# A DeepFM forward pass: the last field's embedding table kept transposed in SBUF and read by column

## The chip, the cores and the metric

The kernel runs on one core of a Trainium2 chip. The metric is the device time of one execution in microseconds (us). Its engines are named as the profile names them: PE is TensorE (PEld its weight loads), DVE is VectorE, ACT is ScalarE, POOL is GpSimd and SP is SyncE; SPq, ACTq, DVEq and PEldq are the instruction streams that these engines' sequencers work through, DMA issues and register loads included.

## The reference, cut to what matters

16384 samples, 39 fields of 26000 rows each, embeddings of 64, a field-wise linear map (`Wt`), a factorization-machine term, a linear term and an MLP of three layers of 400:

```python
idx = x + OFFSETS[None, :]                       # (16384, 39)
sv = sigmoid(sparse_var * 15.0); sv = where(sv > 0.001, sv, 0)
embed_x = emb_table[idx] * sv                    # (16384, 39, 64)
trans = einsum('bfi,foi->bfo', embed_x, Wt) + bt
sum_f = trans.sum(axis=1)
fm = 0.5 * sum(sum_f * sum_f - (trans * trans).sum(axis=1), axis=-1)
lin = lin_table[idx].sum(axis=1) + lin_bias
h = embed_x.reshape(B, -1)
for W, b, g, be in three layers: h = relu((h @ W + b) * (BN_INV * g) + be)
y = sigmoid(lin + fm + h @ Wout + bout)
```

## The kernel before

The samples are worked in 128 tiles of 128 samples, one sample to a partition. Embedding and linear weight of a table row lie side by side, 65 floats (260 bytes). The 39 fields form 20 pairs, and the pairs form five chunks of four pairs (eight fields; the last chunk, c = 4, has seven). A tile's rows land in one of two slots of `rows`.

Rows come by two ways. POOL gathers one field for all 128 samples with one indirect DMA (L266), field after field. Fields 37 and 38, both in the last chunk, are fetched instead as single rows by the queues of SP and ACT, 64 samples each: `fetch_tile` loads 32 byte offsets into registers (L205) and issues a DMA of 260 bytes for each (L210). The table `HW_FIELDS` says which fields go this way in each of 16 successive tiles (a body): both fields in eleven tiles, field 38 alone in five, 27 in all; POOL gathers what is left. The last three tiles of the program are gathered by POOL alone.

Chunk by chunk PE transposes four pairs into PSUM (L301), DVE multiplies them by the gate into `xT` (`scale_x`, L427), and PE multiplies `xT` by the first layer's weights (L311) and by a gated Gram matrix of `Wt` (L313). DVE then leaves the chunk (`leave`): it sums the quadratic term against the raw rows (L433), sums the linear weights (L439) and writes the indices of the tile after next (L450), which frees the slot's chunk for POOL and, after the last chunk, for the two queues (`gather_ready`). Between the chunks of tile t stand the later layers of tile t - 1: `affine`, `relu` and `finish` on DVE, `transpose_z` and `hidden` (L328) on PE. The order on each engine is the one written in the code; PE and DVE wait for each other at each chunk through semaphores, and POOL, SP and ACT run ahead by at most the two slots. DVE's loop (L604) holds two tiles, PE's (L410) and the queues' (L217) sixteen.

Of the kernel before, what the change touches and what calls it, by code (L numbers as in the profile page):

```python
# [4 lines left out]
F32 = mybir.dt.float32  # L5
# [6 lines left out]
P = 128  # L12
# [19 lines left out]
HW_SHORT = (2, 6, 10, 14, 15)  # L32
HW_FIELDS = tuple((F - 1,) if u in HW_SHORT else (F - 2, F - 1) for u in range(16))
# [8 lines left out]


LIN, TSQ, SSQ, MLP, PARTS = 0, CHUNKS, 2 * CHUNKS, 2 * CHUNKS + 1, 2 * CHUNKS + 2

C_ID, C_COEF, C_END = 0, P, P + PARTS
# [4 lines left out]
def fields_of(c):  # L51

    return range(CF * c, min(CF * (c + 1), F))
# [12 lines left out]
def deepfm_kernel(nc, table, hw_table_37, hw_table_38, rx, rx_hw, field_offsets, consts, gate, w1, wt, bt_col, w2, w3, gain, bias, beta,  # L66
                  wout, scalars, hw_index, out):
# [3 lines left out]
    HW_BYTES = hw_table_38.shape[0] * ROW_BYTES  # L71
    assert TILES % BODY == 0 and BODY % 2 == 0 and BODIES >= 2 and rx_hw.shape[0] == BODIES + 1

    ctx = ExitStack()
    with ctx:
# [6 lines left out]
        def sem(name):  # L82
# [15 lines left out]
        gated_gram = sb("gated_gram", [P, PAIRS, P])  # L98
# [7 lines left out]
        gain_raw = sb("gain_raw", [P, LAYERS, H])  # L106
        bias_raw = sb("bias_raw", [P, LAYERS, H])
# [3 lines left out]
        shift_part = sb("shift_part", [P, LAYERS, H])  # L111
# [27 lines left out]
                    for f, one in ((F - 2, hw_table_37), (F - 1, hw_table_38))}  # L139
# [13 lines left out]
        hw_index_out = sem("hw_index_out")  # L153
        stage_in = [[sem(f"stage_in{q}_{s}") for s in range(STAGES)] for q in range(2)]
# [5 lines left out]
        pads_zeroed = sem("pads_zeroed")  # L160
# [30 lines left out]
        def load_stage(eng, q, body, s):  # L191

            at = (STAGES * q + s) * STAGE_ROWS
            eng.dma_start(stage[q][s][0:1, :], hw_index[bass.ds(body, 1), at:at + STAGE_ROWS]).then_inc(stage_in[q][s], 16)  # L194

        def fetch_tile(eng, name, q, u):
# [4 lines left out]
            for b in range(blocks):  # L201
# [3 lines left out]
                eng.load(regs, stage[q][u // PER_STAGE][0:1, at:at + len(js)])  # L205
# [7 lines left out]
        def fetch_bodies(eng, name, q):  # L213
# [3 lines left out]
            with eng.Fori(0, BODIES - 1) as i:  # L217
                for s in range(STAGES):
# [200 lines left out]
        def _(dve):  # L419
# [180 lines left out]
            for c in range(CHUNKS):  # L600
                scale_x(0, 0, c)
                if c:
                    leave(0, 0, c - 1)
# [105 lines left out]
```

## Time and profile before

| | us |
|---|---|
| three runs, median (lowest to highest) | 6007.77 (6006.58 to 6008.07) |
| the profiled execution | 6006.03 |
| its span, first to last instruction | 6004.2 |

| engine | busy in the profiled execution |
|---|---|
| PE | 4121.9 us, 69% |
| DVE | 1773.3 us, 30% |
| POOL | 4512.7 us, 75% |
| ACT | 1.9 us (its queue's DMA issues and register loads do not count as busy) |

Busy shares count neither DMA issues nor the sequencers' own instructions, so a queue that never rests can show as idle here. POOL's share has a gap of issue time after each gather; the list of waits tells whether anything else stands in that gap.

### The profile page before, as it was taken

How to read it: one execution, taken by the hardware profiler on the slowest of the kernel's cores; microseconds unless marked ns; L12 is line 12 of the kernel's file. 1: busy time of each engine (PE TensorE's matmuls, PEld its weight loads, DVE VectorE, ACT ScalarE, POOL GpSimd, SP SyncE). 2: the span in 40 equal slices, each digit the busy share in tenths (PEclk: the TensorE clock that was granted, in tenths of full speed). 3: DMA queues.
4: the chain of work that ended last, by engine and by line, in shares of the span. 5: the costliest groups of instructions: out<-in, count | busy, mean ns of one | idle time of the engine just before them, and what ended most of it. 6: DMA issues, size and time to landing. Idle time of an engine off the chain costs nothing.

```text
span 6004.2 us, 103979 instructions
## 1 busy us (share of the span) xinstructions
PE 4121.9 (69%) x16012; PEld 2533.4 (42%) x16012; DVE 1773.3 (30%) x5151; ACT 1.9 (0%) x3; POOL 4512.7 (75%) x4784
## 2 busy tenths in 40 slices
PE   4676577665776667766676676767767677677778
PEld 3444344443444344434444344434444444444444
DVE  2232233322332223322232232323323233222223
ACT  0000000000000000000000000000000000000000
POOL 7777777777777777777777777777777777777776
PEclk8888788887888888888888888988888888888889
DMA  4222222222222222222222222222222222222221
GB/s 109 29 29 29 28 30 29 29 29 29 30 29 29 29 29 30 29 29 29 29 29 29 29 29 29 29 29 29 29 29 29 29 29 29 29 29 29 29 29 24
DMA packets 213398, 185.74 MB, mean 31 GB/s; under 512 B 131782, under 2 KB 135590, under 8 KB 212454
## 3 DMA queue, kind: packets, MB, share of 16 engines
q0 software_dynamic: 152960, 159.38, 18.3%
q1 hardware_dynamic: 30740, 12.60, 4.3%
q10 hardware_dynamic: 29028, 7.06, 4.3%
q14 instruction: 523, 4.28, 0.2%
q8 instruction: 147, 2.41, 0.2%
HBM read 178.44 MB, written 0.19 MB: 30 GB/s over the span
## 4 chain that ended last, share of the span: by engine, by line
ACTq 67%; issue 13%; PE 9%; DMA 8%; POOL 1%; DVE 1%; SPq 0%; DVEq 0%; POOLq 0%; ACT 0%
ACTq L210 54%; ACTq L205 13%; DMA rows<-hw_table 8%; PE h_ps L311 4%; PE y_ps L328 3%; POOL rows L266 1%; PE x_ps L301 1%; PE q_ps L313 1%; DVE xT L427 1%; DVE q_ps L433 0%; SPq L245 0%; DMA hw_index<-hw_offset 0%; SPq L246 0%; ACTq L194 0%; DVE index L450 0%
## 5 line engine op out<-in xcount | busy, mean ns | idle before, releaser
L266 POOL DMA_INDIRECT rows<-table,index x4780 | 4512.5, 944 | 1467.2 <-issue 1450.8
L311 PE MATMUL h_ps<-w_sb,xT 128*128 128x465 f32 x5120 | 2507.9, 572 | 205.7 <-DVE xT L427 203.1
L301 PE MATMUL x_ps<-const_sb,rows 128*128 128x128 f32 x2560 | 443.3, 301 | 1658.1 <-DMA rows<-hw_table 1412.6
L427 DVE TENSOR_TENSOR xT<-x_ps,gate_sb 128x512 f32<-128x512 f32 x640 | 442.9, 692 | 3555.5 <-PE x_ps L301 3505.9
L313 PEld LDWEIGHTS q_ps<-wt_sb,xT 128*128 128x128 f32 x5120 | 987.3, 193 | 1048.9 <-issue 1048.9
L301 PEld LDWEIGHTS x_ps<-const_sb,rows 128*128 128x128 f32 x2560 | 323.0, 154 | 1693.3 <-DMA rows<-hw_table 1219.1
L313 PE MATMUL q_ps<-wt_sb,xT 128*128 128x128 f32 x5120 | 994.7, 276 | 0.0
L311 PEld LDWEIGHTS h_ps<-w_sb,xT 128*128 128x128 f32 x5120 | 817.3, 196 | 388.4 <-DVE xT L427 165.1
L328 PE MATMUL y_ps<-w_sb,hT 100*128 100x400 f32 x2048 | 930.3, 609 | 0.6 <-DVE hT L478 0.5
L328 PEld LDWEIGHTS y_ps<-w_sb,hT 100*128 100x128 f32 x2048 | 464.9, 239 | 320.8 <-issue 173.8
L433 DVE SCALAR_TENSOR_TENSOR q_ps<-q_ps,rows 128x512 f32<-128x512 f32 x640 | 441.4, 690 | 0.0
L461 DVE TENSOR_TENSOR y_ps<-y_ps,scale_sb 128x400 f32<-128x400 f32 x256 | 149.2, 583 | 435.6 <-PE y_ps L328 435.6
L478 DVE TENSOR_SCALAR hT<-zT_ps 100x512 f32<-100x512 f32 x256 | 176.9, 691 | 3.1 <-PE zT_ps L321 3.1
L321 PE MATMUL zT_ps<-const_sb,z 128*100 128x128 f32 x1024 | 161.1, 282 | 0.1
L450 DVE TENSOR_TENSOR index<-rx_sb,offsets 128x8 int32<-128x8 f32 (+2 forms) x640 | 109.1, 170 | 147.6 <-DVE parts L439 145.6
L321 PEld LDWEIGHTS zT_ps<-const_sb,z 128*100 128x100 f32 x1024 | 122.1, 133 | 0.7 <-DVE z L463 0.3
L439 DVE TENSOR_REDUCE parts<-rows 128x1 f32<-128x8 f32 x640 | 101.1, 158 | 0.0
L433 DVE DVE_READ_ACCUMULATOR q_ps<-q_ps,rows 128x1 f32 x640 | 90.9, 142 | 0.0
L463 DVE TENSOR_TENSOR z<-h_ps,shift_sb 128x465 f32<-128x465 f32 x128 | 82.3, 643 | 4.4
L461 DVE TENSOR_TENSOR h_ps<-h_ps,scale_sb 128x465 f32<-128x465 f32 x128 | 82.3, 643 | 3.4 <-PE q_ps L313 3.4
L463 DVE TENSOR_TENSOR y_ps<-y_ps,shift_sb 128x400 f32<-128x400 f32 x128 | 74.6, 583 | 4.4
L485 DVE SCALAR_TENSOR_TENSOR y_ps<-y_ps,wout_sb 128x400 f32<-128x400 f32 x128 | 74.5, 582 | 4.4
(61 smaller groups left out, 269.7 us busy)
## 6 DMA issues: line engine op xcount, KB each, us to landing
rows<-hw_table SPq DMA_DIRECT2D x13568, 0.3 KB
rows<-hw_table ACTq DMA_DIRECT2D x13568, 0.3 KB
rows<-table,index POOLq DMA_INDIRECT x4780, 3.5
w_sb<-w SPq DMA_DIRECT2D x5, 928.0 KB, 23.2
rx_sb<-rx SPq DMA_DIRECT2D x1, 2457.0 KB, 23.5
wt_sb<-wt SPq DMA_DIRECT2D x1, 1280.0 KB, 9.2
w_sb<-w ACTq DMA_DIRECT2D x2, 625.0 KB
gain_raw<-gain ACTq DMA_DIRECT2D x1, 600.0 KB, 4.9
```

The costliest lines, as they stand in the source:

```text
L205: eng.load(regs, stage[q][u // PER_STAGE][0:1, at:at + len(js)])
L210: eng.dma_start(rows[p:p + 1, u % 2, f // 2, col:col + EW].bitcast(U8), hw_bytes[f][bass.ds(first, ROW_BYTES)].unsqueeze(0)).then_inc(hw_r ...
L266: pool.indirect_dma_start(rows[:, slot, f // 2, f % 2 * EW:(f % 2 + 1) * EW], None, table, bass.IndirectOffsetOnAxis(ap=index[:, slot, f:f ...
L301: last = nc.tensor.transpose(bank[:, j, :], rows[:, slot, k, 1:1 + 2 * E], identity)
L311: nc.tensor.matmul(h_ps[slot][:, 0:H2], xT[:, buf, j, :], w1_sb[:, k, :], start=(k == 0), stop=(k == PAIRS - 1))
L313: last = nc.tensor.matmul(q_ps[buf][:, j, :], xT[:, buf, j, :], wt_sb[:, k, :], start=True, stop=True)
L321: last = nc.tensor.transpose(zT_ps[0:KH, j, :], z[:, KH * j:KH * (j + 1)], identity)
L328: last = nc.tensor.matmul(y_ps[:, 0:H], hT[:, j, :], w23_sb[:, layer, j, :], start=(j == 0), stop=(j == HK - 1))
L427: nc.vector.tensor_tensor(xT[:, buf, :, :], x_ps[buf][:, :, :], g, ALU.mult).then_inc(xT_ready, 1)
L433: nc.vector.scalar_tensor_tensor(q_ps[buf][:, :, :], q_ps[buf][:, :, :], 1.0, rows[:, slot, CP * c:CP * (c + 1), 1:1 + 2 * E], ALU.mult, A ...
L461: nc.vector.tensor_tensor(ps, ps, scale_sb[:, layer, 0:width], ALU.mult).then_inc(z_scaled, 1)
L478: nc.vector.tensor_scalar(hT[:, :, :], zT_ps[0:KH, :, :], 0.0, None, ALU.max).then_inc(hT_ready, 1)
```

## The change

Field 38 is no longer fetched by row. Its table is stored transposed in SBUF (`col_sb`, 128 partitions by 13000: the first 64 partitions hold the embeddings of indices 0 to 12999, the other 64 those of 13000 to 25999). For each tile DVE loads the 128 column numbers into registers, 16 at a time, and copies one column per sample into `col_rows` (`copy_columns`). A mask with the gate keeps the valid half (`scale_columns`), and the product goes into the fourth pair of the last chunk's `xT` without a transpose; the weights of that pair are doubled so that either half may be the valid one. The linear weight of field 38 is picked by two one-hot matmuls on PE and a masked sum on DVE. SP loads per tile the column numbers (512 bytes) and a broadcast of the keys (128 x 256 floats) from DRAM, where set-up code has put them. Single-row fetches now serve fields 36 and 37, 26 of them in 16 tiles. To make room, three set-up buffers are folded into others.

```diff
-HW_SHORT = (2, 6, 10, 14, 15)
-HW_FIELDS = tuple((F - 1,) if u in HW_SHORT else (F - 2, F - 1) for u in range(16))
+COL_FIELD = F - 1
+HW_SHORT = (2, 5, 8, 11, 14, 15)
+HW_FIELDS = tuple((F - 2,) if u in HW_SHORT else (F - 3, F - 2) for u in range(16))
+COL_GROUP = 16
...
 def fields_of(c):
-    return range(CF * c, min(CF * (c + 1), F))
+    return range(CF * c, min(CF * (c + 1), COL_FIELD))
...
+        def load_columns(eng, q, body, u):
+            if q == SP_Q:
+                t, slot = body * BODY + u, u % 2
+                eng.wait_ge(col_freed, t + 1)
+                eng.dma_start(col_stage[slot][0:1, :], col_index[bass.ds(t, 1), :]).then_inc(col_stage_in[slot], 16)
+                eng.dma_start(keys[slot][:, :, :].rearrange("p k s -> p (k s)"),
+                              col_keys[bass.ds(t, 1), :].to_broadcast([P, 2 * P])).then_inc(keys_in[slot], 16)
...
                         eng.wait_ge(gather_ready, i * (BODY * CHUNKS) + (u + 1) * CHUNKS)
                         eng.sem_inc(fetches_begun, 1)
+                        load_columns(eng, q, i, u)
                         fetch_tile(eng, name, q, u)
...
+            def copy_columns(name, nth, slot, g):
+                if g == 0:
+                    dve.wait_ge(col_stage_in[slot], nth * 16 + 16)
+                    dve.sem_inc(columns_begun, 1)
+                ss = range(COL_GROUP * g, COL_GROUP * (g + 1))
+                regs = [dve.alloc_register(f"{name}_{s}") for s in ss]
+                dve.load(regs, col_stage[slot][0:1, ss[0]:ss[-1] + 1])
+                for s, reg in zip(ss, regs):
+                    at = dve.snap(reg, donate=True, min_val=0, max_val=COLS - 1)
+                    last = nc.vector.tensor_copy(col_rows[:, s:s + 1], col_sb[:, bass.ds(at, 1)])
+                last.then_inc(col_copied, 1)
+            def match_keys(t, nth, slot):
+                dve.wait_ge(keys_in[slot], nth * 16 + 16)
+                for n in range(LO_PASSES):
+                    nc.vector.tensor_scalar(one_hot[:, n, :], keys[slot][:, 0, :], const_sb[:, C_LO + n:C_LO + n + 1], None,
+                                            ALU.is_equal).then_inc(one_hot_ready, 1)
+                nc.vector.tensor_scalar(col_mask[:, :], keys[slot][:, 1, :], const_sb[:, C_HALF:C_HALF + 1],
+                                        gate_sb[:, PAIRS - 1:PAIRS], ALU.is_equal, ALU.mult).then_inc(col_mask_ready, 1)
+                nc.vector.tensor_copy(hi_now[:, slot:slot + 1], hi_all[:, bass.ds(t, 1)]).then_inc(hi_copied, 1)
...
+            def tile(t, nth, slot, next_nth):
                 scale_x(t, slot, 0)
                 leave(t - 1, 1 - slot, CHUNKS - 1)
                 affine_1(t - 1, 1 - slot)
+                copy_columns(name + "c", nth, slot, 2)
                 scale_x(t, slot, 1)
                 leave(t, slot, 0)
+                match_keys(t, nth, slot)
                 relu(t - 1, 0)
+                copy_columns(name + "d", nth, slot, 3)
                 scale_x(t, slot, 2)
                 leave(t, slot, 1)
+                copy_columns(name + "e", nth, slot, 4)
                 affine_2(t - 1)
+                copy_columns(name + "f", nth, slot, 5)
                 scale_x(t, slot, 3)
                 leave(t, slot, 2)
+                copy_columns(name + "g", nth, slot, 6)
                 relu(t - 1, 1)
+                copy_columns(name + "h", nth, slot, 7)
+                scale_columns(t, slot)
                 scale_x(t, slot, 4)
                 leave(t, slot, 3)
+                copy_columns(name + "a", next_nth, 1 - slot, 0)
                 finish(t - 1, 1 - slot)
+                copy_columns(name + "b", next_nth, 1 - slot, 1)
...
+            act.dma_start(col_sb[:, :], col_table).then_inc(col_in, 16)
```

On DVE, in the loop over pairs of tiles, this stands before from the end of `affine_1` to `relu`:

```order
L468 SCALAR_TENSOR_TENSOR z,parts<-z 128x64
L425 REGISTER_ALU
L427 TENSOR_TENSOR xT<-x_ps,gate_sb 128x512
L433 SCALAR_TENSOR_TENSOR q_ps,parts<-q_ps,rows 128x512
L439 TENSOR_REDUCE parts<-rows 128x1
L450 ISA
L450 TENSOR_TENSOR index<-rx_sb,offsets 128x8
L477 ISA
L478 TENSOR_SCALAR hT<-zT_ps 100x512
```

and this in the changed kernel, from the same end of `affine_1` into `match_keys` (the ISA and COPY rows of L513 stand sixteen times; L587 is the former L468, L500 the former L427):

```order
L587 SCALAR_TENSOR_TENSOR z,parts<-z 128x64
L510 TENSOR_LOAD col_stage
L513 ISA
L513 COPY col_rows<-col_sb 128x1
...
L497 REGISTER_ALU
L500 TENSOR_TENSOR xT<-x_ps,gate_sb 128x512
L543 SCALAR_TENSOR_TENSOR q_ps,parts<-q_ps,rows 128x512
L558 TENSOR_REDUCE parts<-rows 128x1
L569 ISA
L569 TENSOR_TENSOR index<-rx_sb,offsets 128x8
L518 ISA
L520 TENSOR_SCALAR one_hot<-keys,const_sb 128x128 x2
```

A register load and sixteen pairs of a register operation and a one-element copy now stand between the affine step and the next `scale_x`; seven more such groups stand at the other places that the diff shows.

On SP, at the head of the loop over bodies, this stands before:

```order
L217 ISA
L224 ISA [waits stage_in0_0]
L205 TENSOR_LOAD stage_0 [waits gather_ready]
L210 DMA rows<-hw_table 1x260 x32
L205 TENSOR_LOAD stage_0
```

and this in the changed kernel (L260 and L265 are the former L205 and L210):

```order
L272 ISA
L279 ISA [waits stage_in0_0]
L246 REGISTER_ALU [waits gather_ready]
L247 ISA [waits col_freed]
L247 DMA col_stage<-col_index 1x128
L248 ISA
L248 DMA keys<-col_keys 128x256
L260 TENSOR_LOAD stages
L265 DMA rows<-hw_table 1x260 x32
```

Two more DMAs stand in front of each tile's single rows, behind the same wait for the slot and one more for the column buffers.

## Rows read from the trace of the kernel before

**Rows 1.** The page, part 1: busy time, share and instructions of each engine.
```profile
PE 4121.9 (69%) x16012; PEld 2533.4 (42%) x16012; DVE 1773.3 (30%) x5151; ACT 1.9 (0%) x3; POOL 4512.7 (75%) x4784
```

**Rows 2.** Waits: engine, line waited for, us in total, times, longest.
```profile
POOL rows L266 <- issue: 1450.8, 4751, 0.3
...
POOL rows L266 <- DVE index L450: 12.5, 28, 3.8
```

**Rows 3.** The page, part 5: POOL's gathers.
```profile
L266 POOL DMA_INDIRECT rows<-table,index x4780 | 4512.5, 944 | 1467.2 <-issue 1450.8
```

**Rows 4.** Timeline of POOL's end: start, duration, instruction.
```profile
5979.22 0.94 POOL L266 DMA_INDIRECT rows<-table,index  x1 [0.30 <-issue]
```

**Rows 5.** Waits of PE, and of SP's queue.
```profile
PE x_ps L301 <- DMA rows<-hw_table: 1412.6, 82, 37.2
...
SPq L225 <- DVE index L450: 190.6, 33, 9.2
```

**Rows 6.** Timeline of DVE in a tile without row waits; idle before in brackets.
```profile
3003.05 0.69 DVE L427 TENSOR_TENSOR xT<-x_ps,gate_sb 128x512 f32<-128x512 f32 x1 [2.27 <-PE x_ps L301]
...
3008.55 0.69 DVE L427 TENSOR_TENSOR xT<-x_ps,gate_sb 128x512 f32<-128x512 f32 x1 [3.07 <-PE x_ps L301]
...
3011.24 0.58 DVE L461 TENSOR_TENSOR y_ps<-y_ps,scale_sb 128x400 f32<-128x400 f32 x1 [0.92 <-PE y_ps L328]
...
3015.69 0.69 DVE L427 TENSOR_TENSOR xT<-x_ps,gate_sb 128x512 f32<-128x512 f32 x1 [3.26 <-PE x_ps L301]
...
3021.18 0.69 DVE L427 TENSOR_TENSOR xT<-x_ps,gate_sb 128x512 f32<-128x512 f32 x1 [3.08 <-PE x_ps L301]
...
3023.87 0.58 DVE L461 TENSOR_TENSOR y_ps<-y_ps,scale_sb 128x400 f32<-128x400 f32 x1 [0.93 <-PE y_ps L328]
...
3028.32 0.69 DVE L427 TENSOR_TENSOR xT<-x_ps,gate_sb 128x512 f32<-128x512 f32 x1 [1.97 <-PE x_ps L301]
...
3033.89 0.69 DVE L427 TENSOR_TENSOR xT<-x_ps,gate_sb 128x512 f32<-128x512 f32 x1 [2.30 <-PE x_ps L301]
```

**Rows 7.** Lines 205 and 210: operation, count, duration ns min/median/max.
```profile
L205 SPq TENSOR_LOAD <-stage x424: 2023/2123/2344, 48.3 to 5825.6; - x142
L210 SPq DMA_DIRECT2D rows<-hw_table x13568: 224/225/635, 50.5 to 5838.0; - x200
```

**Rows 8.** Timeline of DVE: L494 by register, then in the unrolled last tile.
```profile
5895.80 0.08 DVE L491 DVE_READ_ACCUMULATOR weighed<-parts,const_sb 128x1 f32 x1
5896.03 0.16 DVE L494 TENSOR_TENSOR logits<-logit,z 128x1 f32 x1
...
5977.34 0.08 DVE L491 DVE_READ_ACCUMULATOR weighed<-parts,const_sb 128x1 f32 x1
5977.45 0.16 DVE L494 TENSOR_TENSOR logits<-logit,z 128x1 f32<-128x1 f32 x1
```

**Rows 9.** Line 410, PE's loop branch over sixteen tiles (the last is not taken).
```profile
L410 PEldq COMPARE_BRANCH  x7: 83/3686/3923, 850.4 to 5295.1; - x7
```

**Rows 10.** Timeline of the start: DVE, then POOL.
```profile
5.03 2.25 DVE L546 TENSOR_SCALAR hw_offset<-hw_offset 9x3584 int32<-9x3584 int32 x1 [1.61 <-DMA hw_offset<-rx_hw]
...
4.38 1.07 POOL L266 DMA_INDIRECT rows<-table,index  x1 [3.93 <-DVE index L542]
5.77 2.32 POOL L266 DMA_INDIRECT rows<-table,index  x1 [0.31 <-issue]
8.40 0.94 POOL L266 DMA_INDIRECT rows<-table,index  x1 [0.30 <-issue]
```

**Rows 11.** Timeline of SP's queue at the start, then DVE's first last chunk.
```profile
2.03 0.43 SPq L242 DMA_DIRECT2D wt_sb<-wt  x1
...
2.98 19.34 SPq L245 DMA_DIRECT2D w_sb<-w  x5
...
46.48 1.12 SPq L194 DMA_DIRECT2D stage<-hw_index  x4
...
107.42 0.69 DVE L427 TENSOR_TENSOR xT<-x_ps,gate_sb 128x512 f32<-128x512 f32 x1 [41.71 <-PE x_ps L301]
```

More of the change, by code:

```diff
@@ L138, in deepfm_kernel @@
         hw_bytes = {f: one.rearrange("v e -> (v e)").bitcast(U8)
-                    for f, one in ((F - 2, hw_table_37), (F - 1, hw_table_38))}
+                    for f, one in ((F - 3, hw_table_36), (F - 2, hw_table_37))}
         first_idx_in = sem("first_idx_in")
@@ L153, in deepfm_kernel @@
         hw_index_out = sem("hw_index_out")
+        col_in = sem("col_in")
+        col_raw_in = sem("col_raw_in")
+        col_keys_out = sem("col_keys_out")
+        col_lin_in = sem("col_lin_in")
+        col_stage_in = [sem(f"col_stage_in{s}") for s in range(2)]
+        keys_in = [sem(f"keys_in{s}") for s in range(2)]
         stage_in = [[sem(f"stage_in{q}_{s}") for s in range(STAGES)] for q in range(2)]
@@ L298, in transpose_rows @@
                 bank = x_ps[(slot * CHUNKS + c) % 2]
-                for j in range(CP):
+                if c == 1 and not (isinstance(body, int) and body == 0 and u == 0):
+                    pe.wait_ge(col_summed, (body * BODY + u) * 2)
+                for j in range(row_pairs(c)):
                     k = CP * c + j
@@ L308, in multiply @@
                     pe.wait_ge(q_summed, t * CHUNKS + c - 1)
+                if c == CHUNKS - 1:
+                    pe.wait_ge(one_hot_ready, (t + 1) * LO_PASSES)
+                    for n in range(LO_PASSES):
+                        nc.tensor.matmul(x_ps[buf][:, CP - 1, 0:HIS], one_hot[:, n, :], col_lin_sb[:, n, :],
+                                         start=(n == 0), stop=(n == LO_PASSES - 1))
+                    pe.wait_ge(col_scaled, t + 1)
                 for j in range(CP):
@@ L407, in _ @@
                 pe.wait_ge(w1_in[c], 16)
+                if c == CHUNKS - 1:
+                    pe.wait_ge(col_lin_in, 16)
                 multiply(0, 0, c, first=True)
@@ L519, in last_tile @@
                 finish(t, slot)
-            def tile(t, slot):
+            def tile(t, nth, slot, next_nth):
+                name = f"col{slot}"
                 scale_x(t, slot, 0)
@@ L597, in _ @@
             dve.wait_ge(rest_idx_in, 16)
-            for c in range(CHUNKS):
+            nc.vector.tensor_scalar(hi_raw[:, :], rx_sb[:, COL_FIELD:TILES * F:F], LO.bit_length() - 1, None,
+                                    ALU.arith_shift_right).then_inc(col_step, 1)
+            dve.wait_ge(col_step, 2)
+            nc.vector.tensor_copy(hi_all[:, :], hi_raw[:, :]).then_inc(col_step, 1)
+            dve.wait_ge(col_step, 3)
+            for c in range(CHUNKS):
+                if c == CHUNKS - 1:
+                    dve.wait_ge(col_in, 32)
+                    for g in range(COL_GROUPS):
+                        copy_columns(f"first{g}", 0, 0, g)
+                    match_keys(0, 0, 0)
+                    scale_columns(0, 0)
                 scale_x(0, 0, c)
@@ L603, in _ @@
                     leave(0, 0, c - 1)
+            for g in range(COL_AHEAD):
+                copy_columns(f"second{g}", 0, 1, g)
             with dve.Fori(0, PAIR_LOOPS) as i:
-                tile(i * 2 + 1, 1)
-                tile(i * 2 + 2, 0)
+                tile(i * 2 + 1, i, 1, i + 1)
+                tile(i * 2 + 2, i + 1, 0, i + 1)
             last_tile(TILES - 1, 1)
@@ L655 @@
     consts[:, C_COEF + MLP] = 1.0
+    consts[:, C_COEF + COL_TSQ] = -0.5
+    consts[:, C_COEF + COL_LIN] = 1.0
+    for n in range(LO_PASSES):
+        consts[:, C_LO + n] = np.arange(P) + P * n
+    consts[:, C_HALF] = np.arange(P) // E
     gate = np.zeros((FP, E), np.float32)
     gate[:F] = asnp(L0_rec_sparse_var)
+    gate[F:] = gate[F - 1]
     gate = gate.reshape(PAIRS, P).T
```

167 lines of the change are left out of this document (131 added, 36 removed).

## The prediction

> **What bounds the kernel now.** I read the engine line first: POOL is busy 75% and no engine more [rows 1], which alone names no bound. The list of waits does: POOL's idle time is 1450.8 us of issue, about 0.30 us after each gather, and only 12.5 us of waiting for indices [rows 2]. So POOL never rests. One gather costs (4512.5 + 1450.8) / 4780 = 1.2476 us [rows 3]; 4780 of them, from 4.4 us on [rows 10] and with the 12.5 us of waits, end at 5980, and the last one does (5979.22 + 0.94) [rows 4]. What follows it, the last chunk and the last tile's later layers, takes 24 us to the end of the span at 6004.2.
>
> Next the other engines' waits. PE waits 1412.6 us for single rows, in 82 long waits, and SP's queue waits 190.6 us for a free slot [rows 5]. The single-row queues are thus nearly as tight as POOL, with some 24 us to spare in each body of 16 tiles. Last I read DVE in a tile without row waits: from 3003.05 to 3033.89 is 30.84 us, of which it idles 3.07 + 0.92 + 3.26 + 3.08 + 0.93 + 1.97 + 2.30 = 15.53 [rows 6]. It works 15.3 us of a tile; POOL needs 46.6 (4780 / 128 x 1.2476).
>
> **The change part by part.** *POOL.* Before: 39 x 128 - 27 x 8 + 4 = 4780 gathers. After: 38 x 128 - 26 x 8 + 4 = 4660. 120 fewer at 1.2476 are -149.7 us. A tile then takes POOL 45.4 us.
>
> *SP and ACT.* Each queue loses 64 rows per body: two register loads of 2.12 us and 64 issues of at least 0.225 us [rows 7], 18.6 us together. SP gains two DMAs per tile. The trace has an issue to 128 partitions at 0.43 us and a row's at 0.225 [rows 7, 11]; 16 x 0.7 with the register work is 11 us. SP's body shortens by 7, POOL's by 15 x 1.2476 = 18.7, so SP keeps about 12 of its 24 us. I take nothing. If that cover goes, the columns come late and DVE waits with every row of the tile behind it.
>
> *DVE, the columns.* No row shows a register load on DVE or a one-element copy by register. SP and ACT load 32 registers in 2.12 to 2.24 us [rows 7]; half of that, 1.1, is the lower bound for 16, all of it, 2.24, the upper. I take 1.3, half and a small fixed part. For the copy: L494 starts 0.23 us after the operation in front of it when its address comes from a register, and 0.11 us when it is constant [rows 8]. The register costs 0.12, and I take 0.125 per copy, the next one's execution lying under it. Below, 0.08, the length of the shortest operation there; above, 0.12 + 0.16 = 0.28, nothing overlapping [rows 8]. A group is 1.3 + 16 x 0.125 = 3.3 us (2.4 to 6.7), eight are 26.4.
>
> About 2 us come off, since three of the loads stand behind an operation of some 0.6 us that the sequencer need not wait for. The masks, the scaling, the three operations added to the last chunk's `leave` and their waits I put at 1.7 us from DVE's short operations of 0.16 us [rows 8], and half a taken loop branch at 1.8: DVE's loop grows to some 650 instructions, and PE's long loop pays 3.7 us for its branch against 0.08 when it is not taken [rows 9]. DVE's tile is then 15.3 + 26.4 - 2 + 1.7 + 1.8 = 43.2 us (36 to 70). At 43.2 it stays under POOL's 45.4, and the copies lie in time in which DVE waits now. The margin is only 2.2 us, 0.27 per group: what is late next is DVE itself. DVE also loses the freedom to run short tiles at 30.8 us between the long ones; I take +5 us for the whole run (0 to 60).
>
> *POOL and DVE in SBUF.* At the start a DVE operation from SBUF to SBUF (L546) runs from 5.03 to 7.28 us. POOL's gather that begins at 5.77 takes 2.32 us in place of 0.94 [rows 10]: it stood still for 1.38 of the 1.51 us in which both ran. `match_keys` brings three such operations per tile. L546 took 2.25 us for 3584 elements [rows 10], so 128 elements are 0.08 plus a fixed part, say 0.15 us; POOL is inside a gather for 0.944 of 1.2476 us. 3 x 0.15 x 0.76 x 128 is 44 us if all of it counts; I take +35 (0 to 58). The page "SBUF — State Buffer" of the Trainium skill (section "Who interferes with whom") has the rule: a one-source VectorE operation in a two-port mode holds a port pair that GpSimd shares, and the other blocks fully. Rows 10 agree with it.
>
> *The start.* ACT now loads 128 x 13000 x 4 bytes = 6.66 MB beside SP's weights. Five loads of 0.95 MB kept SP issuing for 19.34 us, 246 GB/s [rows 11]; at that rate the table takes 27 us. The row queues begin at 46.48 [rows 11], and the first last chunk is multiplied at 107.42; each later start is a later second and third tile, for which POOL must hold. +18 us (0 to 27). PE's two small matmuls and the end of the last tile: +1.
>
> *The sum.* -149.7 + 35 + 5 + 18 + 1 = -90.7. The span goes from 6004.2 to 5913.5; the execution adds 1.8 around it (6006.03), and it lies 1.7 below the median of the runs. So 5917 us.
>
> **The rivals.** *DVE's loop becomes the bound.* For it: the margin of 0.27 us per group, and two prices that no row shows. Against it: both nearest rows lie inside it. It decides from a group of 3.6 us on. With a load of 1.7 and copies of 0.15, a group is 4.1, a tile 49.6, and 107 + 126 x 49.6 + 30 = 6390 us; slightly over the point, 3.75 us, it is 6020. The page "Runtime: NRT & Kernel Launch" (section "Instruction fetch mechanics") of the Trainium skill would make it worse, with about 200 ns for each register loaded, from HBM: 3.2 us per load, 58 us a tile, an estimated 7500 us in all. Rows 7 show 66 to 70 ns per register, and the measured rows decide; the sum does not use the page.
>
> *The copies block POOL.* 128 one-element copies per tile go from SBUF to SBUF, as L546 did. If each stops a gather for its 0.08 us, POOL loses 128 x 0.08 x 0.76 = 7.8 us a tile, 1000 us in all, and the kernel takes 6900 us; at half the price 6400. It decides early: the change saves POOL 149.7 / 128 = 1.17 us a tile, and 9 ns per copy eat that. For it speaks the full stop in rows 10; against it that a copy of one element has no second half to fetch by a second port, and that the trace has no such copy. [...]
>
> *The gain goes to the single rows.* If SP's added DMAs and the later start weigh more than I take, the queues set the pace: half a microsecond a tile more is 64 us, 5980 in all.
>
> **How the numbers follow.** Forecast, POOL still the bound: 0.61, with its own range of 5850 to 5990 (all unknown terms at nothing, or near their upper ends). DVE's loop: 0.14, from 5990 to 7000, of which 0.02 within no change. Copies block POOL: 0.17, 6150 to 6900. Single rows: 0.08, 5930 to 6010, of which 0.06 is faster. About 0.2% is what a measurement of this kernel can tell from no change. Faster by more: 0.61 + 0.06 = 0.67. Within: 0.02 + 0.02 = 0.04. Slower: 0.12 + 0.17 = 0.29. The range for 8 in 10 takes the forecast, the single rows and the nearer parts of the two slow rivals: 5845 to 6330.
>
> **What would show it.** Right: 4660 gathers at 1.25 to 1.26 us with POOL's waits still in the tens of microseconds, DVE near 43 us of each 45.6, TENSOR_LOAD on DVE at 1.1 to 1.6 us, copies 0.12 to 0.13 us apart. Ports: gathers longer than 0.944 us wherever copies stand. DVE's loop: POOL waiting for L569's index by microseconds in each tile, and PE waiting for `xT` at every chunk. Single rows: PE's waits for them undiminished. My forecast is wrong if POOL's median gather grows by over 0.1 us or a group of columns takes over 3.6 us.

## The result, and the profile after

| | before | after |
|---|---|---|
| median of 4 runs (lowest to highest), us | 6007.18 (6006.32 to 6008.07) | 5972.58 (5971.6 to 5976.53) |
| span of the profiled execution, us | 6004.2 | 5974.7 |

After to before is 0.9943, with a 95% interval of 0.9931 to 0.9956: 34.6 us faster, where the forecast was 5917, 90 us faster. The direction was right, and the gain is less than half of the forecast's.

Engines of the changed kernel (the page, part 1), beside [rows 1]:

```profile
PE 4259.8 (71%) x16396; PEld 2604.6 (44%) x16396; DVE 3835.7 (64%) x22820; ACT 1.9 (0%) x3; POOL 4400.0 (74%) x4664
```

DVE's busy time has more than doubled, POOL's has fallen by the 120 gathers. The gathers (part 5) and POOL's waits (engine, line waited for, us in total, times, longest) answer to [rows 2, 3]:

```profile
L328 POOL DMA_INDIRECT rows<-table,index x4660 | 4399.8, 944 | 1499.8 <-issue 1382.6
```

```profile
POOL rows L328 <- issue: 1382.6, 4524, 1.7
POOL rows L328 <- DVE index L569: 113.4, 135, 8.1
```

A gather still takes 944 ns. But POOL now waits 113.4 us for the index that says a place for rows is free, 12.5 us before. Its last gather and the end of the program, beside [rows 4] (timeline: start, duration, instruction, idle before):

```profile
5899.06 0.94 POOL L328 DMA_INDIRECT rows<-table,index  x1 [0.30 <-issue]
...
5972.09 0.16 DVE L614 TENSOR_TENSOR logits<-logit,z 128x1 f32<-128x1 f32 x1
5972.29 0.40 ACT L794 ACTIVATE probs<-logits,out_bias 128x128 f32<-128x128 f32 x1 [5949.91 <-DVE logits L614]
5972.72 0.36 SPq L317 DMA_DIRECT2D out<-probs  x1
```

These rows split the difference into three terms, which serve for all runs below. *Gathers*: their number by 1.2476 us. *Held*: what POOL needs beyond that from its first start to its last end; after, 5900.0 - 4.13 - 4660 x 1.2476 = 82.1 us; before, 5980.16 - 4.38 - 4780 x 1.2476 = 12.2 us [rows 4, 10]. *Tail*: the span less POOL's last end; after 74.7 us, before 24.0. So -149.7 (gathers) + 69.9 (held) + 50.7 (tail) is -29.1, and the spans differ by 29.5. The saving came in full; 121 us of it were given back, 69.9 on the way and 50.7 at the end.

The longer tail is DVE's lag. Its first scaling of the last tile, before and then after:

```profile
5943.69 0.69 DVE L427 TENSOR_TENSOR xT<-x_ps,gate_sb 128x512 f32<-128x512 f32 x1 [3.15 <-PE x_ps L301]
```

```profile
5914.72 0.69 DVE L500 TENSOR_TENSOR xT<-x_ps,gate_sb 128x512 f32<-128x512 f32 x1
```

Before, DVE began the last tile 36.5 us ahead of POOL's last end; now it begins it 14.7 us behind. That is 51 us later, as much as the tail has grown.

The waits of PE and of SP's queue, beside [rows 5]:

```profile
PE h_ps L382 <- DVE xT L500: 989.9, 383, 30.0
PE x_ps L366 <- DMA rows<-hw_table: 642.9, 62, 38.2
...
SPq L280 <- DVE index L569: 174.1, 36, 11.6
...
SPq L260 <- DVE index L569: 32.8, 7, 13.0
```

PE's waits for single rows have halved, not because rows come sooner but because DVE is later (e6 below, with the row queues as before, shows the same). The chain of waits (part 4), after and then before:

```profile
SPq 40%; ACTq 18%; issue 17%; DMA 11%; DVE 8%; PE 4%; DVEq 3%; ACT 0%
```

```profile
ACTq 67%; issue 13%; PE 9%; DMA 8%; POOL 1%; DVE 1%; SPq 0%; DVEq 0%; POOLq 0%; ACT 0%
```

58% of the path lies in the two queues that issue single rows, and POOL isn't in it. But before the change it already ran through ACT's queue for 67% and through POOL for 1%, though POOL waited only 12.5 us for its indices: the queues and POOL were level, where the prediction took POOL as the bound and the queues as nearly as tight. What is new is that POOL now waits for the loop of queues, PE and DVE. Two tiles show how. First DVE's scalings (L500), one per chunk, in a short stretch without a wait for rows, beside [rows 6], then in the next tile, of two fields, behind another of two:

```profile
3448.88 0.69 DVE L500 TENSOR_TENSOR xT<-x_ps,gate_sb 128x512 f32<-128x512 f32 x1 [3.27 <-issue]
...
3479.82 0.56 DVE L500 TENSOR_TENSOR xT<-x_ps,gate_sb 128x384 f32<-128x384 f32 x1 [1.51 <-PE x_ps L366]
3490.35 0.69 DVE L500 TENSOR_TENSOR xT<-x_ps,gate_sb 128x512 f32<-128x512 f32 x1
...
3510.70 0.69 DVE L500 TENSOR_TENSOR xT<-x_ps,gate_sb 128x512 f32<-128x512 f32 x1
3535.59 0.56 DVE L500 TENSOR_TENSOR xT<-x_ps,gate_sb 128x384 f32<-128x384 f32 x1 [16.42 <-PE x_ps L366]
3549.03 0.69 DVE L500 TENSOR_TENSOR xT<-x_ps,gate_sb 128x512 f32<-128x512 f32 x1 [3.06 <-issue]
```

The first tile takes 3490.35 - 3448.88 = 41.5 us, though DVE hardly waits in it; before, such a tile took 30.8. The second waits 16.42 us for its rows at the last chunk and takes 58.7. POOL's pace is 45.4. Before, POOL's pace was 46.6 us and DVE made good 15.8 us of such a wait in each tile without one; now it makes good 3.9 in this tile, and the next wait is there first. The starts of L500 give the balance over tiles 16 to 111. Less its wait at the last chunk a tile takes 42.0 us in the mean (every second one has DVE's loop branch in it), and these waits, up to 16.6 us in the second tile of each pair of long ones, come to 61 us in 16 tiles. 16 x 42.0 + 61 is 733, and the 16 tiles take 734 us, where POOL needs 727. SP's queue shows the other side of the loop, at the end of the short tile that it issues next:

```profile
3542.07 3.44 SPq L265 DMA_DIRECT2D rows<-hw_table  x11
3545.70 0.23 SPq L240 DMA_DIRECT2D stages<-hw_index  x1
3551.56 0.24 SPq L247 DMA_DIRECT2D col_stage<-col_index  x1
3551.99 0.36 SPq L248 DMA_DIRECT2D keys<-col_keys  x1
3554.56 3.61 SPq L265 DMA_DIRECT2D rows<-hw_table  x10
```

SP is done with a tile at 3545.9 and stands until 3551.6, when DVE, in chunk 0 of the following tile (L500 at 3549.03), has freed a place. So DVE waits for the queue in a long tile, and the queue for DVE behind a short one. In the fence these are the last rows of the short tile, the load of the next stage, and after the wait the two column DMAs and the first rows of a long tile.

The columns' own prices, beside [rows 7 to 9]:

```profile
L510 DVEq TENSOR_LOAD <-col_stage x1024: 1093/1098/1355, 86.7 to 5946.3; - x171
...
3464.37 1.87 DVE L513 COPY col_rows<-col_sb 128x1 f32 x16 [1.07 <-issue]
```

The first row gives the shortest, median and longest load of 16 registers in ns, the second a whole group: 1.1 us of load and 16 copies in 1.87 us, (1.87 - 0.154) / 15 = 0.114 us apart. A group is 3.0 us.

### The profile page after: what moved, and what is told of

Its sections match the earlier page's. It is cut to its first block, busy times and chain, and to the rows that moved or that the text cites. A ratio compares the mean times of both kernels' runs of the same rounds, so it can differ in the third digit from the quotient of the medians.

```text
span 5974.7 us, 139570 instructions
## 1 busy us (share of the span) xinstructions
PE 4259.8 (71%) x16396; PEld 2604.6 (44%) x16396; DVE 3835.7 (64%) x22820; ACT 1.9 (0%) x3; POOL 4400.0 (74%) x4664
## 4 chain that ended last, share of the span: by engine, by line
SPq 40%; ACTq 18%; issue 17%; DMA 11%; DVE 8%; PE 4%; DVEq 3%; ACT 0%
SPq L265 30%; ACTq L265 15%; DMA rows<-hw_table 10%; SPq L260 8%; ACTq L260 4%; DVE col_rows L513 3%; DVEq L510 2%; PE h_ps L382 2%; DVE xT L500 1%; DVE q_ps L543 1%; PE y_ps L399 1%; PE x_ps L366 1%; DVE y_ps L580 1%; DVE y_ps L582 1%; PE q_ps L384 0%
## 5 line engine op out<-in xcount | busy, mean ns | idle before, releaser
L328 POOL DMA_INDIRECT rows<-table,index x4660 | 4399.8, 944 | 1499.8 <-issue 1382.6
L382 PE MATMUL h_ps<-w_sb,xT 128*128 128x465 f32 x5120 | 2699.0, 611 | 991.6 <-DVE xT L500 989.9
L513 DVE COPY col_rows<-col_sb 128x1 f32 x16384 | 1931.5, 154 | 1002.1 <-issue 994.1
L384 PEld LDWEIGHTS q_ps<-wt_sb,xT 128*128 128x128 f32 x5120 | 1049.1, 205 | 1159.4 <-issue 1159.4
L500 DVE TENSOR_TENSOR xT<-x_ps,gate_sb 128x512 f32<-128x512 f32 (+1 forms) x640 | 425.6, 665 | 855.8 <-PE x_ps L366 639.1
L399 PE MATMUL y_ps<-w_sb,hT 100*128 100x400 f32 x2048 | 841.6, 560 | 18.5 <-DVE hT L597 17.2
L366 PE MATMUL x_ps<-const_sb,rows 128*128 128x128 f32 x2432 | 391.1, 283 | 642.9 <-DMA rows<-hw_table 642.9
L543 DVE SCALAR_TENSOR_TENSOR q_ps<-q_ps,rows 128x512 f32<-128x512 f32 (+1 forms) x640 | 424.3, 663 | 0.0
L377 PEld LDWEIGHTS x_ps<-col_lin_sb,one_hot 128*128 128x128 f32 x512 | 77.8, 202 | 103.9 <-issue 74.8
L377 PE MATMUL x_ps<-col_lin_sb,one_hot 128*128 128x102 f32 x512 | 83.5, 287 | 41.9 <-DVE xT L500 41.1
L558 DVE TENSOR_REDUCE parts<-rows 128x1 f32<-128x8 f32 (+1 forms) x640 | 101.2, 158 | 0.0
```

The costliest lines, as they stand in the source:

```text
L328: pool.indirect_dma_start(rows[:, slot, f // 2, f % 2 * EW:(f % 2 + 1) * EW], None, table, bass.IndirectOffsetOnAxis(ap=index[:, slot, f:f ...
L366: last = nc.tensor.transpose(bank[:, j, :], rows[:, slot, k, 1:1 + 2 * E], identity)
L382: nc.tensor.matmul(h_ps[slot][:, 0:H2], xT[:, buf, j, :], w1_sb[:, k, :], start=(k == 0), stop=(k == PAIRS - 1))
L384: last = nc.tensor.matmul(q_ps[buf][:, j, :], xT[:, buf, j, :], wt_sb[:, k, :], start=True, stop=True)
L399: last = nc.tensor.matmul(y_ps[:, 0:H], hT[:, j, :], w23_sb[:, layer, j, :], start=(j == 0), stop=(j == HK - 1))
L500: nc.vector.tensor_tensor(xT[:, buf, 0:n, :], x_ps[buf][:, 0:n, :], g, ALU.mult).then_inc(xT_ready, 1)
```

## The experiments

In the tables "PE rows" is PE's wait for single rows and "SP" the waits of SP's queue for a free place, summed over all its lines (in the changed kernel the two lines of the fences above, 206.9 us, 26 per body of 16 tiles). Times are medians, the rest is from the profiled execution, in us. The kernel before was run beside each group, with medians from 6006.96 to 6011.47, so a difference of two times from different groups is open by some 4 us; the ratios to before take this out.

### Four kernels against the changed one: DVE's tile, SP's DMAs, the order, the start

**Fewer columns** (`e1`):

```diff
-                ss = range(COL_GROUP * g, COL_GROUP * (g + 1))
+                ss = range(COL_GROUP * g, COL_GROUP * g + 4)
```

> The changed kernel, with 4 of each 16 columns loaded into registers and copied, the other 12 left at zero; order, queues and schedule stay. It leaves 3/4 of the last field's columns out of the sums. DVE's tile loses about 8 x 12 x (0.07 + 0.115) = 17 us and falls from some 41 to 42 us to about 30 (DVE waits then take part of it). Theory 1 (the slower DVE tile keeps the kernel from making good the waits for single rows, and carries a lag of a tile to the end): POOL's 113 us of waits for its index fall under 40, what follows POOL's last gather falls from 74.7 to 25 to 30 us, and the time goes from 5972.6 to 5870 to 5900 us. Rival A (SP's two added DMAs per tile make the single rows late) and rival B (the new order of tiles with two fields does): 5960 to 5975, POOL's waits unchanged. Rival C (the late start): no change of the lag, 5960 to 5975.

**SP's column DMAs issued for two tiles alone** (`e2`): `load_columns` is called for tiles 0 and 1 ahead of the loop, and DVE's waits on its semaphores become `>= 16`.

> The changed kernel, with the two DMAs of SP that bring a tile's column indices and keys issued for the first two tiles alone; all other tiles use these two tiles' columns, so the last field's part of the sums is another one. DVE does all its work, SP's queue loses 252 DMAs and the waits before them. Theory 1 (DVE's tile): SP's queue starts a row sooner by about a microsecond per tile, ACT's does not, and the later of the two decides: 5960 to 5975. Rival A (these DMAs make the rows late): the 110 us that the forecast missed come mostly back, 5870 to 5920, and PE's waits for the single rows fall from 643 us to under 400.

**24 fields, long and short in turn** (`e3`):

```diff
-HW_SHORT = (2, 5, 8, 11, 14, 15)
+HW_SHORT = (1, 3, 5, 7, 9, 11, 13, 15)
```

> The changed kernel, with 24 single-row fields in 16 tiles in place of 26: every second tile one field, so that no two tiles with two fields follow each other. POOL gets 16 gathers more (4676 in all, 20 us at 1.2476). Theory 1 together with rival B (the waits for rows come from the pairs of long tiles, and DVE at 41 to 42 us a tile is too slow to make them good): PE's waits for rows fall from 643 to under 150 us, POOL's waits for its index under 50, the tail after POOL's last gather to 25 to 35 us, and the time is 5890 to 5930 in spite of the 20 us. If DVE's tile alone were the bound, or the start: 5985 to 5995, the 20 us added.

**A small table** (`e4`):

```diff
-            act.dma_start(col_sb[:, :], col_table).then_inc(col_in, 16)
+            act.dma_start(col_sb[:, 0:1024], col_table[:, 0:1024]).then_inc(col_in, 16)
```

> The changed kernel, with 1024 of the 6500 columns of the last field's table loaded (0.5 in place of 3.3 MB) and the index masked to them, so the last field's part of the sums is another one. The rest stays. If the late start goes through to the end: the queues of single rows begin some 15 us sooner and the time falls by 12 to 20 us, to 5952 to 5961. Theory 1 (body and tail are paced by row waits and DVE, and the lag is what it is however the first tile begins): the first tiles come sooner, but the end by less than 8 us, 5965 to 5973. Rival C (the start is the main loss): 5930 or less.

(The table's size is wrong in that text: it has 13000 columns, 6500 KB, of which this kernel loads 1024, 512 KB.)

| kernel | time | to before (95%) | gathers | held | tail | PE rows | SP |
|---|---|---|---|---|---|---|---|
| after | 5972.58 | 0.9943 (0.9931 to 0.9956) | 4660 | 82.1 | 74.7 | 642.9 | 206.9 |
| e1, a quarter of the columns | 5901.10 | 0.9816 (0.9801 to 0.9831) | 4660 | 41.7 | 39.8 | 1517.1 | 95.7 |
| e2, column DMAs once | 5914.35 | 0.9838 (0.9825 to 0.9852) | 4660 | 38.5 | 48.9 | 545.6 | 330.0 |
| e3, 24 in turn | 5885.76 | 0.9792 (0.9777 to 0.9807) | 4676 | 12.6 | 29.5 | 54.7 | 603.6 |
| e4, small table | 5961.07 | 0.9915 (0.9902 to 0.9929) | 4660 | 67.8 | 73.5 | 646.9 | 213.0 |

Theory 1 was right on e1 in kind (71.5 us back, a microsecond outside its range; POOL's waits for its index are 55.4 and the tail 39.8, both higher than it said) and wrong on e2: it gave SP's DMAs 12 us at most, and they are worth 58.2. That is rival A's range, though PE's waits for rows fell to 545.6 and not under 400. So neither holds alone. After e2 the chain of waits moves from SP's queue to ACT's, which has no column DMAs and had the chain before the change too, and with 24 fields in turn to POOL. The chains of e2 and of e3:

```profile
ACTq 60%; issue 16%; DMA 9%; DVE 8%; PE 4%; DVEq 2%; SPq 1%; ACT 0%
```

```profile
POOL 55%; issue 22%; DVE 8%; PE 6%; DMA 3%; DVEq 3%; SPq 3%; ACTq 1%; POOLq 0%; ACT 0%
```

With 24 fields POOL makes 16 gathers more, the rest is untouched, and the kernel is 86.8 us faster than with 26: POOL's waits for its index fall from 113.4 to 16.5 us, PE's for rows from 642.9 to 54.7. It ended 4 us under its expected range. Waits of POOL and PE in e3:

```profile
POOL rows L328 <- DVE index L569: 16.5, 39, 4.9
...
PE x_ps L366 <- DMA rows<-hw_table: 54.7, 8, 37.2
```

The start (e4) is worth 11.5 us by the times and 17 by the ratios to before, about what was expected if it goes through to the end. SP's queue loads its stages at 50.35 in place of 67.25, so the table's load delays the queues by 17 us; POOL's waits in the first 300 us fall from 17.5 to 1.5. Stages on SP's queue, in after and in e4:

```profile
67.25 1.18 SPq L240 DMA_DIRECT2D stages<-hw_index  x4
```

```profile
50.35 1.18 SPq L241 DMA_DIRECT2D stages<-hw_index  x4
```

### Where in the loop, and DVE alone

The second theory: the row queues pace the body. SP's work without waits can be worked out from its rows of after (operation, count, shortest, median and longest ns, first and last start), beside [rows 7]:

```profile
L265 SPq DMA_DIRECT2D rows<-hw_table x13056: 224/228/707, 72.5 to 5800.5; - x198
```

```profile
L260 SPq TENSOR_LOAD <-stages x408: 2026/2122/2286, 70.3 to 5788.3; - x136
```

The 13056 rows are issued in 5728 us. Less 408 loads of 2.122, 206.9 us of waits and 128 x 0.86 for the column DMAs (in the fence of SP's queue above, from 3551.56 to the next row at 3554.56, less a load and 0.02, it is 0.86), a row takes 0.348 us. A body is then 1664 x 0.348 + 52 x 2.12 + 16 x 0.86 = 703 us, and POOL's is 582.5 x 1.2476 = 727. Before it is 13568 rows in 5787.5 us, less 424 loads of 2.123 [rows 7] and 219.0 of waits: the 190.6 of [rows 5] and two lines more of the same list.

```profile
SPq L205 <- DVE index L450: 23.7, 5, 8.4
...
SPq L232 <- DVE index L450: 4.7, 1, 4.7
```

That is 0.344 a row, and 1728 x 0.344 + 54 x 2.12 = 709 against POOL's 745 (712 in the expectation of e6, which was worked out without the two lines). What was to be seen: whether the 26 us of waits per body on top come from the place of the copies or from DVE's whole tile.

**No copies behind chunk 4** (`e5`): groups 0 and 1 move from behind the last chunk of the tile before to the gap ahead of chunk 1, so that no copies stand between a tile's single rows and the release of their place; the other six move up or down by a gap at most.

> The changed kernel with the same work, where the two groups of column copies that stand behind chunk 4 (between the arrival of a tile's single rows and the DVE operation that frees their place, some 6 us) are moved into the same tile's earlier gaps, so that all eight stand before chunk 4. DVE's sum of work and SP's DMAs stay. Theory 2 (the two row queues pace the body: in SP's 734 us a body lie 571 of row issues, 111 of register loads, 14 of column DMAs and 28 of waits for a free place; the copies lengthen these waits because they delay the release): the waits fall by some 6 us at each of about four places in a body, the body goes back to POOL's 727, POOL is held for 30 to 45 us in place of 82, the tail falls from 75 to 50: 5895 to 5930 in place of 5972.6. Theory 1 (the sum of DVE's work per tile counts, not its place): 5965 to 5980.

**The kernel before with the copies** (`e6`), in `tile` of the kernel before:

```diff
                 affine_1(t - 1, 1 - slot)
+                copy_columns(f"col{slot}c", 2)
                 scale_x(t, slot, 1)
...
                 leave(t, slot, 3)
+                copy_columns(f"col{slot}a", 0)
                 finish(t - 1, 1 - slot)
+                copy_columns(f"col{slot}b", 1)
```

> The kernel before with eight groups of 16 register loads and one-element copies added to DVE's loop, at the places where the changed kernel has them, out of a small table of zeros and with their result unused; schedule, queues and POOL as before. Theory 2: DVE's tile grows from 31 to about 40 us, the waits for a free place grow by some 15 us a body; before has about 33 us between SP's work without waits (712 a body) and POOL's 745, and needs 29 of them for its waits, so about 10 us a body come on top, and 15 to 25 at the end: 6040 to 6110 in place of 6007. If DVE's longer tile only matters together with SP's column DMAs: 6005 to 6020.

**Another order of the 26** (`e7`): `HW_SHORT = (2, 5, 7, 10, 13, 15)`.

> The changed kernel with the same 26 single-row fields in 16 tiles, the six tiles with one field at 2, 5, 7, 10, 13 and 15 in place of 2, 5, 8, 11, 14 and 15: four pairs of long tiles in a row in place of five, and no two short tiles in a row. Theory 2 (a queue waits for a free place only behind a short tile, and the waits are what makes the body longer than POOL's): the place behind 14 and 15, where SP waits 6 and 18 us, is spread, and some 10 us a body come back: 5900 to 5940. If only the count of rows matters, not the order: 5965 to 5980.

**No copies behind and one DMA** (`e8`):

```diff
-                eng.dma_start(col_stage[slot][0:1, :], col_index[bass.ds(t, 1), :]).then_inc(col_stage_in[slot], 16)
...
-                              col_keys[bass.ds(t, 1), :].to_broadcast([P, 2 * P])).then_inc(keys_in[slot], 16)
+                              col_keys[bass.ds(t, 1), :].to_broadcast([P, 3 * P])).then_inc(keys_in[slot], 16)
```

> The changed kernel with the same work, with no copies behind chunk 4 (as in the run that does this alone) and with one column DMA per tile in place of two: the indices lie behind the keys in one row of 384 words, so SP issues one DMA to 128 partitions. Theory 2 (waits and queue work add up in SP's body): 28 us of waits fall by some 15 and 14 us of DMA work by 6, SP's body without POOL would be 713, POOL's 727 decides, POOL is held for about 20 us, all of it at the start, and the tail is 35 to 45 us: 5870 to 5895. If the two don't add up (one of them already leaves POOL as the bound): the same as the better one alone, within 8 us.

| kernel | time | to before (95%) | gathers | held | tail | PE rows | SP |
|---|---|---|---|---|---|---|---|
| before | 6007.18 | 1 | 4780 | 12.2 | 24.0 | 1412.6 | 219.0 |
| e6, before with copies | 6094.39 | 1.0147 (1.0130 to 1.0164) | 4780 | 53.8 | 66.1 | 841.0 | 317.7 |
| e5, no copies behind | 5960.92 | 0.9922 (0.9905 to 0.9939) | 4660 | 67.4 | 74.3 | 484.7 | 132.1 |
| e7, another order of 26 | 5964.71 | 0.9929 (0.9913 to 0.9946) | 4660 | 65.2 | 79.1 | 683.4 | 188.2 |
| e8, no copies behind, one DMA | 5935.13 | 0.9881 (0.9864 to 0.9897) | 4660 | 41.5 | 72.4 | 465.5 | 180.3 |

e6 is the plainest run of the study. It has no column DMAs, no large table, no keys, no other schedule: the copies alone, on an engine that is busy 60% with them, make the kernel before 87 us slower. Engines, POOL's waits and PE's waits of e6:

```profile
PE 4220.1 (69%) x16012; PEld 2566.0 (42%) x16012; DVE 3637.9 (60%) x21281; ACT 1.9 (0%) x3; POOL 4513.9 (74%) x4784
```

```profile
POOL rows L272 <- DVE index L456: 71.9, 97, 6.6
...
PE x_ps L307 <- DMA rows<-hw_table: 841.0, 69, 36.3
```

The copies raise POOL's waits from 12.5 us [rows 2] to 71.9, cut PE's waits for rows by 40% (by 54% in the change), and lengthen the tail by 42 us, where 15 to 25 were expected. POOL's busy time stays at 4513.9 (4512.7 before), so it isn't stopped in its gathers.

e5 and e7 are misses of the second theory: the place of the copies behind chunk 4 is worth 11.7 us and not 40 to 75, the order of 26 fields 7.9 and not 30 to 70. e8 came to 5935 and not to 5870 to 5895: the one DMA is worth 26 us beyond e5, and its tail is still 72.4. It brings 192 KB a tile where the two brought 128.5, so the cost goes with the issues on the queue and not with the bytes. What counts most is neither a place nor an order but the two sums, DVE's work in a tile and a queue's work in a body.

### Both causes at once, the order at 24, and two candidates

**A quarter of the columns and their DMAs once** (`e11`), e1 and e2 in one kernel.

> The changed kernel with both suspected causes taken away at once: 4 of 16 columns copied (the other 12 stay zero) and the column DMAs issued for the first two tiles alone, so the last field's part of the sums is another one. Alone, the first left POOL held for 41.7 us with a tail of 39.8 (5901), the second 38.5 with 48.9 (5914). If the two are all that kept the change from its saving: POOL held for about 15 us, all at the start, a tail of 25 to 30 as before the change, 4.1 + 4660 x 1.2476 + 15 + 28 + 2 = 5863, within 5856 to 5872. If something else stands behind them (contention in SBUF, the pairs of long tiles in themselves, the start): 5890 to 5914, no better than the better one alone.

**24 fields in pairs** (`e12`): `HW_SHORT = (2, 3, 6, 7, 10, 11, 14, 15)`, two long tiles and then two short ones.

> The changed kernel with 24 single-row fields in 16 tiles, as in the run where long and short tiles stand in turn (5885.8, POOL held for 12.6 us, tail 29.5), but with two long tiles followed by two short ones: 4676 gathers and the same queue work, another order. If the count of rows is what counts (the queues' work against POOL's pace): 5880 to 5892. If the pairs count as well, because a place for rows comes free only two tiles later and DVE, at 41 us a tile, can't make up in a short tile what it waits in a long one: PE's waits for single rows stay above 250 us (54.7 in turn, 643 with 26), the tail is over 40 us: 5895 to 5930.

**Candidates** (`e9`, `e10`): one column DMA as in e8, copies where the change has them, `GATHERED_LAST = ()`, and 24 fields in turn, or 25:

```diff
-HW_SHORT = (2, 5, 8, 11, 14, 15)
+HW_SHORT = (1, 3, 6, 8, 10, 12, 15)
...
-GATHERED_LAST = (13, 14, 15)
+GATHERED_LAST = ()
```

> A candidate: the changed kernel with 24 single-row fields in 16 tiles (long and short in turn), one column DMA per tile in place of two, and single rows in the last three tiles too, which POOL gathers now: 4672 gathers in place of 4676 in the run with 24 alone. If POOL is the bound there, as its 12.6 us of holding and its tail of 29.5 us say, only the four gathers come off, 5 us, and the DMA in SP's queue is worth nothing: 5876 to 5884 against 5885.8. If the rows of the last three tiles come late at the end: 5886 to 5900.

> A candidate: as the one with 24 fields, one DMA and rows to the end, but 25 fields in 16 tiles (short tiles 1, 3, 6, 8, 10, 12 and 15; two pairs of long tiles in a body): 4664 gathers, 10 us fewer. If the queues keep up with two such pairs a body: 5866 to 5876. If each pair makes DVE wait for rows and the wait isn't made good before the next, as with 26: POOL is held again and the tail is 40 us or more: 5885 to 5910.

| kernel | time | to before (95%) | gathers | held | tail | PE rows | SP |
|---|---|---|---|---|---|---|---|
| e11, both causes out | 5870.11 | 0.9773 (0.9758 to 0.9788) | 4660 | 25.5 | 24.7 | 1126.2 | 232.3 |
| e12, 24 in pairs | 5896.54 | 0.9810 (0.9794 to 0.9827) | 4676 | 27.1 | 31.0 | 78.2 | 657.4 |
| e9, 24, one DMA, rows to the end | 5883.68 | 0.9795 (0.9782 to 0.9809) | 4672 | 13.7 | 35.8 | 45.8 | 706.1 |
| e10, 25, one DMA, rows to the end | 5878.49 | 0.9786 (0.9773 to 0.9799) | 4664 | 13.6 | 39.7 | 126.0 | 448.7 |

e11 came within 7 us of its sum (5863) and into its range. Its span is 136.0 us under that of before: -149.7 for the gathers, +13.3 held, +0.7 tail. So the two sums kept the change from its saving, and behind them is the start: in the first 300 us POOL waits 13.9 us for its index, before 0.3. The row queues and POOL are then about level, as before the change, and e11's chain has both:

```profile
ACTq 53%; issue 15%; POOL 11%; DMA 10%; PE 8%; DVE 2%; SPq 1%; DVEq 0%; POOLq 0%; ACT 0%
```

The two are not separate prices: alone they are worth 71.5 and 58.2 us, together 102.5, as if each frees part of the same slack. The gathers of e11, with the masks and a quarter of the copies, and of e3, with all of them:

```profile
L329 POOL DMA_INDIRECT rows<-table,index x4660 | 4399.4, 944 | 1443.6 <-issue 1413.0
```

```profile
L328 POOL DMA_INDIRECT rows<-table,index x4676 | 4414.5, 944 | 1435.5 <-issue 1415.3
```

e12's time lies at the lower end of the range for pairs that count, 10.8 us over the order in turn, but neither the waits nor the tail that pairs were to bring are there. Its span is 16.0 us longer than e3's; POOL is held for 14.5 of them. In its first 300 us POOL waits 16.8 us for its index, in e3 7.1: there the queues start late and the first two tiles are both long. That these two together make the difference is argued, not shown. Over the rest of the run POOL waits 7.3 us in e12 and 9.4 in e3, so there the order of 24 makes no difference, and it is mostly the count of rows that counts. Waits of POOL in that stretch, e3 and then e12:

```profile
POOL rows L328 <- DVE index L569: 7.1, 8, 4.9
```

```profile
POOL rows L328 <- DVE index L569: 16.8, 7, 8.5
```

e10 lies between its two expectations: POOL is held for no more than with 24, so the queues keep up with two pairs a body, but the tail is 39.7. It beats both kernels: 0.9786 of before, and its interval lies wholly under that of the changed kernel. It is a version of the whole computation, 94 us faster than the changed kernel. The rows to the end were no gain: e9 has four gathers fewer than e3 and a tail 6.3 us longer. Left to win in e10 are some 15 us of tail over the 24.0 of before; what they consist of wasn't tried.

## Why the prediction was wrong

The forecast's span was 5913.5, measured 5974.7. The step that failed is the price of filling the idle time in the loop of queues, PE and DVE: +5 for DVE's lost freedom to run short tiles, nothing for SP's column DMAs, +1 for the end. The runs put 83 us on DVE's part (e6, on the kernel before), 58 on SP's (e2), and 102.5 on three quarters of the copies and all of SP's DMAs together (e11).

- **POOL, -149.7: right.** 4660 gathers at 944 ns, and e11 shows the saving reach the end once nothing else holds POOL.
- **DVE's group, 3.3 us (2.4 to 6.7): right, a little high.** 1.1 + 1.87 = 3.0 us; a tile less its row waits is 42.0 us in the mean, forecast 43.2, both with the loop branch, and below POOL's 45.4 as it said. The rival of DVE's loop as the bound did not come.
- **The port, +35 (0 to 58): nothing.** The full stop in [rows 10] was an operation of 3584 elements per partition; `match_keys` and 16384 copies leave the gathers at 944 ns. The Trainium skill's "SBUF — State Buffer" (section "Who interferes with whom") has a VectorE operation in a two-port mode and GpSimd block each other in full. The long operation agrees, here and in e6 (2.34 us for the gather, below); no run shows it in POOL's time for `match_keys` or the copies. DVE's longest `match_keys` operations are longer than its median ones (0.53 against 0.28 us, below), so some of the waiting may be on its side. The rival that the copies block POOL fell with it.
- **The start, +18: about right.** The table makes the queues start 17 us later, and 11.5 us of that (17 by the ratios) reach the end (e4).
- **The loss of DVE's freedom to run short tiles at 30.8 us, +5 (0 to 60): the larger part of the step that failed**, together with the end of the last tile, +1. The copies alone cost the kernel before 83.3 us of span (e6): 41.6 of holding and 42.0 of tail. The forecast asked whether DVE's tile stays under POOL's, found 43.2 under 45.4 and priced the rest as a detail. But before, PE's 1412.6 us of waits for rows were harmless only because DVE ran the tiles between them in 30.8 us. At 42.0 it gains 3.4 us a tile on POOL, 54 in 16 tiles, and the rows' lateness costs it 61 in the same 16. So it stays behind, gives places back late, and begins the last tile 51 us later against POOL than before: that is the tail, which the forecast had at +1.
- **SP and ACT, "I take nothing": wrong.** The forecast saw 24 us of SP's waits in a body (27, with the two lines that [rows 5] doesn't show) and took the half that it believed left as cover. e2 shows that the 0.86 us per tile cost 58 us. The waits for a place are no spare time: they come back in each body, whoever is slow (26 us in the changed kernel, where SP's 703 us of work leave 24 to POOL's 727), because with two places the queue can't run ahead behind a short tile.
- **The rival of the single rows, at 0.08, came nearest.** It named 5980 us and the queues as the pace. Its ground, SP's added DMAs and the late start, is part of it; DVE's tile is the larger part, and the forecast had that under another heading. Its sign, PE's waits for rows undiminished, did not come: they halved, since a later DVE covers them. Nor did either sign that the forecast named for being wrong: the gather and the group of columns cost what it said.

Held and tail make it exact. The terms that hold POOL were put at 35 + 5 + 18 = 58 us, and came to 69.9, of other parts than forecast. The end was put at 1, and came to 50.7. That the first sum is so near is luck: without the port's 35, which nothing here paid, the forecast would have stood at 5878.5 and missed by 96 us in place of 61.

## What to carry to other kernels

A share of idle time on an engine that takes part in a loop with two places is not free to fill: before adding work to it, set what it gains per tile on the bound after a late delivery (here 15.8 us before, 3.4 after, 54 in 16 tiles) against how much and how often the delivery is late (61 us in the same 16). That its own tile is shorter than the bound's pace isn't enough. A waiting queue is not a queue with slack: subtract its work from the pace of the bound, and ask whether its waits would move or vanish. Where a chain of waits passes to another engine under a small edit, give work back to the engine that was the bound (here two fields in sixteen tiles, for 86.8 us) rather than shave the members of the loop one by one.

## What the runs showed of the hardware that was not expected

DVE's copies of one element per partition, by an address from a register, start 0.114 us apart; each lasts 0.154 us, and they overlap. 16384 of them beside POOL's indirect gathers leave a gather at 944 ns in the mean. The operations of `match_keys`, shortest, median and longest in ns:

```profile
L520 DVE TENSOR_SCALAR one_hot<-keys,const_sb x256: 272/281/529, 111.5 to 5933.1; 128x128 f32<-128x128 f32 x128
```

Loading 16 registers from SBUF takes DVE's sequencer 1.098 us, 69 ns for each, nearly as on SP's queue (2.12 us for 32, 66 each). A row's DMA occupies its queue for 0.35 us, with the register moves, where the issue itself shows as 0.225.

The long stop of [rows 10] comes again in e6, whose set-up has the same DVE operation:

```profile
4.99 2.01 DVE L570 TENSOR_SCALAR hw_offset<-hw_offset 9x3584 int32<-9x3584 int32 x1 [1.85 <-DMA hw_offset<-rx_hw]
```

```profile
5.49 2.34 POOL L272 DMA_INDIRECT rows<-table,index  x1 [0.30 <-issue]
```

In the changed kernel's set-up two operations of 128 elements per partition lie wholly inside POOL's first gather, and it takes 1.08 us, as in e2, where the first such operation starts at its end:

```profile
4.58 0.23 DVE L689 TENSOR_SCALAR col_first<-col_raw 128x128 int32<-128x128 int32 x1 [0.38 <-DMA col_raw<-rx_col]
4.72 0.22 DVE L690 TENSOR_SCALAR col_key<-col_raw 128x128 f32<-128x128 int32 x1
```

```profile
4.13 1.08 POOL L328 DMA_INDIRECT rows<-table,index  x1 [3.67 <-DVE index L682]
```
